# One tower of a Trainium2 kernel: bias ahead of the inner products, convolution parts between the outer products, one epsilon moved to ScalarE

## The chip, the cores and the metric

One Trainium2 chip; the kernel runs on 8 of its cores. Each core takes 4 of the 32 sequences and does the same work on its own data, so no core waits for another. The metric is device microseconds of the slowest core, the median over runs. The engines of a core are TensorE (PE; its weight loads are PEld), VectorE (DVE), ScalarE (ACT), GpSimd (POOL) and SyncE (SP, which only starts DMAs here).

## The reference

For each of 32 sequences (128 rows of width 1024), three blocks are added one after another. Cut to what matters:

```
h  = s4d_kernel(x)                       # 128 rows x 1024
y  = layernorm(h) @ Win.T + bin          # rows of width 128
for layer in range(4):                   # "the tower"
    z = silu(layernorm(y) * ln1_w + ln1_b)
    z = long convolution of z along the rows with powers of a complex number per channel, real part
    y = y + z * scl
    z = layernorm(y) * ln2_w + ln2_b
    z = silu(z @ W1.T + b1) @ W2.T + b2  # 128 -> 512 -> 128
    y = y + z
h  = h + layernorm(y) @ Wout.T + bout
h  = h + experts(layernorm(h))           # base 1024 x 1024 product plus top-2 of 8 low-rank experts
```

All is float32. The change touches the tower alone.

## The kernel before, in words

The program has four parts in time: the S4D kernel and the projection (to about 99 us of the profile), the tower (99 to 163 us), the output product of the tower (163 to 183 us, woven with the last tower work), and the base and expert products of the 4 sequences (to the end). Every engine has its own instruction stream, written out by hand in Python; engines meet only through semaphores, and an engine that waits holds up everything behind it in its stream.

**The tower's pipeline.** A tower item k is one layer of one sequence: `seqs[k]` gives sequence `c = k % 4`, layer `lay = k // 4` and buffer `u = k % 2`; there are 16 items. `slots(run)` calls each engine's `slot(t, stage)` for t = 0 to 18, with `stage[q] = t - q` the item that is in its q-th stage. So in slot t four items are under way, one of each sequence:

- stage 0: first norm. VectorE takes the row statistics (`statistics`, `aggregate`), adds epsilon to the variance (`ve`, L976), GpSimd raises it to the power -0.5 (`rs`, L485), VectorE normalises (`xn`, L954), TensorE transposes it (`turned(k, 0)`, L1286), ScalarE applies weight, bias and Silu (`act_s`, L676).
- stage 1: convolution. It is rewritten as two real recurrences: `uc` (VectorE, L971) and `us` (GpSimd, L481) are products of `act_s` with cosines and sines; two scans (`scan_c` L982, `scan_s` L986), and two products (L990, L994), all on VectorE; then TensorE adds the two parts to the stream (L1327 and L1332, two passes each), which ends with `t_conv`.
- stage 2: second norm, like stage 0 with w = 1; the transpose is `turned(k, 1)` and ScalarE writes `zb` (L668).
- stage 3: TensorE forms four inner products with W1 (`hidden`, L1296, two passes each), ScalarE applies Silu to each (`hid`, L656; each waits for a pair of products), TensorE adds the bias b2 (L1301, a product over one row, two passes) and the four outer products with W2 (`unhidden`, L1304, two passes each), which end with `t_w2`.

Each sequence's running stream y lies in a PSUM bank of its own (`STREAM`) and is accumulated there by TensorE. One `ve` and one `rs` instruction serve both norms of a slot (two columns). The item that enters stage 0 in slot t had its previous layer in stage 3 in slot t - 1. For the first four items the stream still has to be copied into PSUM (L1325, two more passes in the slots 1 to 4), and stage 0 reads `res` in SBUF.

**Other work in the same slots.** ScalarE rounds a chunk of the later weights (`leading`, L645, 0.69 us) after `hid`; GpSimd subtracts it from the original one slot later (`rest_chunk`, L467, two SBUF inputs, 1.57 us) right after `rs`. In the slots 16 and 17 the final norm of the first two sequences is woven in: `front_statistics(0)` (L1020, behind slot 16's normalisation on VectorE, waits for `t_w2` of item 13, which is stage 3 of slot 16), GpSimd's `rsf` (L471), `front_norm(0)` (L1033), `front_turned(0)` (L1347), `front_z(0)` (L685, writes `zf` and `zh`), and `zl` (L1038). In slot 18 TensorE does `front_wout(0)` and `front_wout(1)` between the inner and the outer products of item 15; VectorE adds the result to `kt` (L1046), ScalarE rounds it (`xh`, L693), VectorE forms the rest (`xl`, L1067), and the first base product (L1369) waits for `xl`.

The order of one slot before is, on TensorE: inner products, bias, four outer products, first convolution part, `turned(stage[2], 1)`, second convolution part, `turned(stage[0], 0)`. On ScalarE: `hid` x4, `leading`, `zb`, `act_s`. On VectorE: statistics (stage 0's item first), aggregates, `uc`, `ve`, `scan_c`, `scan_s`, the two products, `xn` of the second norm, `xn` of the first. On GpSimd: `us`, `rs`, `rest_chunk`.

Of the kernel before, what the change touches and what calls it, by code (L numbers as in the profile page):

```python
# [12 lines left out]
ALU = mybir.AluOpType  # L13
ACT = mybir.ActivationFunctionType
# [6 lines left out]
D = 128  # L21
NL = 4
FC = 4
# [15 lines left out]
EPS = 1e-5  # L39
# [23 lines left out]
STREAM = (2, 3, 6, 7)  # L63
# [25 lines left out]
def wait(eng, semaphore, value):  # L89

    if value > 0:
        eng.wait_ge(semaphore, value)
# [36 lines left out]
def normed(stage):  # L129

    w = [q // 2 for q in (0, 2) if stage[q] is not None]
    return slice(w[0], w[-1] + 1) if w else None


def build_program(nc, x1, x2, params, vecs_in, bin_in, win_t, w1_t, w2_t, b2_in, wout_t, wcat_t, bbase_in,
                  lora_b, out):
    with ExitStack() as ctx:
# [20 lines left out]
        b2 = held(ctx, "b2", [1, NL, D])  # L158
# [4 lines left out]
        ident = held(ctx, "ident", [P, P])  # L163
        over_l = held(ctx, "over_l", [P, P])
        ones = held(ctx, "ones", [1, P])
# [11 lines left out]
        psum = ctx.enter_context(nc.psum_tensor("psum", [P, 8, 512], F32))  # L177
# [329 lines left out]
        def _(act):  # L507
# [137 lines left out]
                nc.scalar.copy(dst, src).then_inc(w_hi, 1)  # L645

            def slot(t, stage):
                k = stage[3]
                if k is not None:
                    c, lay, u = seqs[k]  # L650
                    wait(act, t_w2, k - 1)
                    for f in range(FC):
                        bank, at = hidden_at(f)

                        act.wait_ge(t_w1, FC * k + f // 2 * 2 + 2)
                        a(hid[:, u, f], psum[:, bank, at:at + H], ACT.Silu, bias=vec(B1 + lay * FC + f)).then_inc(t_hid, 1)  # L656
                if t == 2:

                    act.wait_ge(w_sum, 2)
                    a(wsum[:, LATE_COLUMNS], psum[:, LATE_BANK, :], ACT.Copy, scale=float(L)).then_inc(w_sums, 1)  # L660
                for i in leading_in(t):
                    leading(i)
                k = stage[2]
                if k is not None:
                    c, lay, u = seqs[k]
                    act.wait_ge(t_tp[1], k + 1)
                    wait(act, t_w1, FC * (k - 1))
                    a(zb[:, u], psum[:, 1, 0:H], ACT.Identity, bias=vec(LN2B + lay),  # L668
                      scale=vec(LN2W + lay)).then_inc(t_s[1], 1)
                k = stage[0]  # L670
                if k is not None:
                    c, lay, u = seqs[k]
                    act.wait_ge(t_tp[0], k + 1)
                    wait(act, t_us, k - 1)
                    wait(act, t_uc, k - 1)
                    a(act_s[:, u], psum[:, 0, 0:H], ACT.Silu, bias=vec(LN1B + lay),  # L676
                      scale=vec(LN1W + lay)).then_inc(t_s[0], 1)
                if t == LAST_PAIR0 + 1:
                    front_z(0)
# [17 lines left out]
            for c in range(C):  # L697
                u = c % 2
# [15 lines left out]
        def _(dve):  # L714
# [242 lines left out]
            def slot(t, stage):  # L957
                norms = [(stage[q], q // 2) for q in (0, 2) if stage[q] is not None]
                k = stage[1]
                for n in norms:  # L960

                    if n[1] or t == 0 or t >= C:
                        statistics(*n)
                for n in norms:
                    aggregate(*n)
                if k is not None:
                    c, lay, u = seqs[k]
                    if k == 0:
                        dve.wait_ge(s_tab, 2)
                    dve.wait_ge(t_s[0], k + 1)  # L970
                    tt(uc[:, u], act_s[:, u], cos_t[:, lay], ALU.mult).then_inc(t_uc, 1)  # L971
                w = normed(stage)
                if w is not None:
                    for k_, w_ in norms:
                        dve.wait_ge(t_mv[w_], k_ + 1)
                    ts(ve[:, t % 2, w], mv[:, t % 2, w, 1], EPS, None, ALU.add).then_inc(t_ve, 1)  # L976
                if k is not None:
                    modulus = cols[:, 6, lay:lay + 1].broadcast_to([P, H])
                    dve.wait_ge(t_uc, k + 1)

                    wait(dve, t_conv, k - 1)
                    v.tensor_tensor_scan(scan_c[:, u], modulus, uc[:, u], cols[:, 12, lay:lay + 1], ALU.mult,  # L982
                                         ALU.add).then_inc(t_sc, 1)
                if k is not None:
                    dve.wait_ge(t_us, k + 1)
                    v.tensor_tensor_scan(scan_s[:, u], modulus, us[:, u], cols[:, 13, lay:lay + 1], ALU.mult,  # L986
                                         ALU.add).then_inc(t_ss, 1)
                if k is not None:
                    dve.wait_ge(t_sc, k + 1)
                    tt(scan_c[:, u], scan_c[:, u], cos_s[:, lay], ALU.mult).then_inc(t_mc, 1)  # L990
                    if k == 0:
                        dve.wait_ge(s_tab, 3)
                    dve.wait_ge(t_ss, k + 1)
                    tt(scan_s[:, u], scan_s[:, u], sin_s[:, lay], ALU.mult).then_inc(t_ms, 1)  # L994
                if t + 2 < C:

                    for b in range(NB - 1):
                        block_residual(b, [t + 2])
                if t == LAST_PAIR0 + 1:
                    front_norm(0)  # L1000
                for n in reversed(norms):
                    normalise(t, *n)
                if t == LAST_PAIR0 + 2:
                    front_zl(0)
                    front_x0(0, 0)
                    front_xl(0, 0)
                    front_x0(0, 1)
                    front_x0(1, 1)
                if t + 1 < C:

                    block_residual(NB - 1, [t + 1])
                    statistics(t + 1, 0)
                if t == LAST_PAIR0:
                    front_statistics(0)
# [140 lines left out]
        def _(pe):  # L1155
# [132 lines left out]
            def hidden(k):  # L1288
                c, lay, u = seqs[k]
                pe.wait_ge(t_s[1], k + 1)  # L1290
                for f in range(FC):
                    bank, at = hidden_at(f)
                    if f % 2 == 0:

                        wait(pe, t_hid, FC * (k - 1) + f + 2 if k else 0)
                    mm(psum[:, bank, at:at + H], w1[:, lay, f * P:(f + 1) * P], zb[:, u], start=True,  # L1296
                       stop=True).then_inc(t_w1, 1)

            def unhidden(k):
                c, lay, u = seqs[k]  # L1300
                mm(psum[:, STREAM[c], 0:D], ones[:], b2[:, lay], start=False, stop=False, skip_group_check=True)  # L1301
                for f in range(FC):
                    pe.wait_ge(t_hid, FC * k + f + 1)
                    ins = mm(psum[:, STREAM[c], 0:D], hid[:, u, f], w2[:, lay, f], start=False, stop=(f == FC - 1),  # L1304
                             skip_group_check=True)
                ins.then_inc(t_w2, 1)

            def slot(t, stage):
                k = stage[3]
                if k is not None:  # L1310
                    hidden(k)
                    if t == LAST_PAIR0 + 2:
                        front_wout(0)

                        pe.wait_ge(t_hid, FC * NL * C)
                        front_wout(1)
                    unhidden(k)
                k = stage[1]
                if k is not None:
                    c, lay, u = seqs[k]  # L1320
                    if lay == 0:

                        pe.wait_ge(s_res, FREED[c])
                        wait(pe, w_sums, 2 if STREAM[c] == LATE_BANK else 0)
                        mm(psum[:, STREAM[c], 0:D], ident[:], res[:, c], start=True, stop=False, skip_group_check=True)  # L1325
                    pe.wait_ge(t_mc, k + 1)
                    mm(psum[:, STREAM[c], 0:D], scan_c[:, u], ident[:], start=False, stop=False, skip_group_check=True)  # L1327
                if stage[2] is not None:
                    turned(stage[2], 1)
                if k is not None:  # L1330
                    pe.wait_ge(t_ms, k + 1)
                    mm(psum[:, STREAM[c], 0:D], scan_s[:, u], ident[:], start=False, stop=True, skip_group_check=True).then_inc(t_conv, 1)  # L1332
                if stage[0] is not None:
                    turned(stage[0], 0)
                if t < 2:
                    late_means(2 + t)
                if t == LAST_PAIR0 + 1:
                    front_turned(0)
# [160 lines left out]
```

## Time and profile before

| | |
|---|---|
| runs | 243.65 us median (243.56 to 244.12) |
| profiled execution | 243.53 us; its span 241.7 us on the slowest core |
| spans of the cores | 240.5 to 241.7 us |
| granted TensorE clock | 0.975 to 0.986 by core; 1.00 from 98.5 to 183.3 us |
| busy share of the span | PE 86%, DVE 83%, ACT 53%, POOL 36% |
| chain that ended last | PE 56%, DVE 21%, ACT 16% |
| tower, 119.7 to 159.1 us | 39.4 us: PE busy 36.9, DVE 35.1, POOL 32.6, ACT 28.0 |

The span runs from the first to the last instruction of a core; the rest of the execution's time (1.8 us) lies around it. A busy share is the share of time in which an engine has an instruction in hand, waiting for a port included. A float32 product is two passes (two MATMUL rows); passes overlap, so a pass is recorded with 0.275 us though one can begin every 0.11 us.

### The profile page before, as it was taken

Reading aid. Unit: us, or ns where it says so; the run is one execution under the profiler, and the core shown is the slowest. Engines: PE = TensorE matmul, PEld = TensorE weight load, DVE = VectorE, ACT = ScalarE, POOL = GpSimd, SP = SyncE. Lnnn points to the kernel's source line nnn. Section 1 sums busy time; section 2 is a strip of 40 time slices with the busy share of each in tenths; the row PEclk is TensorE's granted clock in tenths of the full one; section 3 lists DMA queues with packets and bytes.
Section 4 is the critical chain, followed back from the end, with each engine's and each line's share of the span. In section 5 each row is a group of like instructions: output and inputs, shape, how many; then the busy total and the mean of one; then the engine's idle time right before and its main releaser. Section 6 shows DMA issues by size and latency. Waiting matters only on the chain.

```text
span 241.7 us, 4435 instructions; the slowest of 8 cores (240.5 to 241.7 us)
## 1 busy us (share of the span) xinstructions
PE 207.4 (86%) x1566; PEld 177.1 (73%) x1566; DVE 200.7 (83%) x524; ACT 128.9 (53%) x321; POOL 86.2 (36%) x131
## 2 busy tenths in 40 slices
PE   0559992689899999778899999988999999999992
PEld 0533572679899897435787778776889989899892
DVE  3988799999999994899999889884679976686762
ACT  3499999199666657346577677656234210301000
POOL 4988000000000001158787788779032040140400
PEclk9999999599999999999999999999999999999997
DMA  4999970000000000000000000000000110201002
GB/s 109 291 315 324 307 299 1 0 0 3 3 0 3 3 0 4 1 0 0 0 3 1 3 0 0 4 1 0 0 3 0 59 30 0 88 0 63 26 0 87
DMA packets 5719, 12.27 MB, mean 51 GB/s; under 512 B 577, under 2 KB 3521, under 8 KB 5186
## 3 DMA queue, kind: packets, MB, share of 16 engines
q1 hardware_dynamic: 5698, 12.00, 15.7%
q8 instruction: 12, 0.20, 0.3%
q14 instruction: 9, 0.07, 0.1%
HBM read 9.90 MB, written 2.10 MB: 50 GB/s over the span
## 4 chain that ended last, share of the span: by engine, by line
PE 56%; DVE 21%; ACT 16%; issue 4%; DMA 1%; DVEq 0%
PE psum L1369 6%; PE psum L1371 6%; PE psum L1370 6%; PE psum L1304 6%; PE psum L1296 6%; PE psum L1233 4%; PE psum L1234 4%; ACT zb L668 3%; PE psum L1249 2%; PE psum L1301 2%; DVE res L886 2%; DVE far_d L835 2%; DVE much_d L305 2%; PE psum L1261 2%; DVE fine_d L308 2%
## 5 line engine op out<-in xcount | busy, mean ns | idle before, releaser
L1233 PE MATMUL psum<-much_d,fine_d 128*64 128x64 f32 x256 | 32.5, 230 | 4.8 <-DVE much_d L865 4.7
L1369 PE MATMUL psum<-wbh,xh 128*128 128x324 f32 (+1 forms) x96 | 33.4, 348 | 0.0
L1371 PE MATMUL psum<-wbh,xl 128*128 128x324 f32 (+1 forms) x96 | 32.5, 339 | 0.0
L1370 PE MATMUL psum<-wbl,xh 128*128 128x324 f32 (+1 forms) x96 | 32.5, 338 | 0.0
L1234 PE MATMUL psum<-much_d,fine_d 128*64 128x64 f32 x256 | 31.9, 228 | 0.0
L1233 PEld LDWEIGHTS psum<-much_d,fine_d 128*64 128x64 f32 x256 | 26.1, 143 | 6.2 <-DVE much_d L865 5.4
L615 ACT ACTIVATE kt<-psum 64x256 f32<-64x256 f32 (+1 forms) x32 | 19.0, 594 | 17.2 <-PE psum L1234 16.9
L441 POOL TENSOR_TENSOR rsk<-rsk,powers 128x3 f32<-128x3 f32 (+1 forms) x2 | 1.4, 716 | 74.3 <-DVE rsk L879 74.3
L1234 PEld LDWEIGHTS psum<-much_d,fine_d 128*64 128x64 f32 x256 | 26.2, 144 | 0.0
L467 POOL TENSOR_TENSOR wbl<-wraw,wbh 128x580 fp32r<-128x580 f32 x16 | 24.8, 1550 | 0.0
L656 ACT ACTIVATE hid<-psum,vecs 128x128 f32<-128x128 f32 x64 | 18.2, 368 | 7.5 <-PE psum L1296 7.5
L1296 PE MATMUL psum<-zb,w 128*128 128x128 f32 x128 | 18.4, 287 | 3.5 <-ACT zb L668 3.5
L1166 PE MATMUL psum<-wraw,over_l 128*128 128x512 f32 (+1 forms) x48 | 19.1, 547 | 2.5 <-DMA wraw<-wcat_t 2.5
L305 DVE TENSOR_TENSOR much_d<-xw,far_d 128x512 f32<-128x512 f32 x32 | 20.6, 684 | 0.1
L308 DVE TENSOR_TENSOR fine_d<-tab_d 128x512 f32<-128x512 f32 x32 | 20.6, 683 | 0.0
L1296 PEld LDWEIGHTS psum<-zb,w 128*128 128x128 f32 x128 | 15.5, 191 | 6.9 <-ACT zb L668 6.9
L1371 PEld LDWEIGHTS psum<-wbh,xl 128*128 128x128 f32 x96 | 18.0, 188 | 1.4
L1369 PEld LDWEIGHTS psum<-wbh,xh 128*128 128x128 f32 x96 | 18.1, 189 | 1.3
L1370 PEld LDWEIGHTS psum<-wbl,xh 128*128 128x128 f32 x96 | 18.1, 188 | 1.3
L1304 PE MATMUL psum<-w,hid 128*128 128x128 f32 x128 | 18.5, 288 | 0.0
L1304 PEld LDWEIGHTS psum<-w,hid 128*128 128x128 f32 x128 | 15.5, 191 | 1.9
L502 POOL TENSOR_TENSOR rso<-rso,powers 128x1 f32<-128x1 f32 x4 | 2.6, 647 | 39.5 <-DVE rso L1091 39.5
(248 smaller groups left out, 516.1 us busy)
## 6 DMA issues: line engine op xcount, KB each, us to landing
wraw<-wcat_t SPq DMA_DIRECT2D x4, 1160.0 KB, 15.1
w<-w_t SPq DMA_DIRECT2D x2, 1024.0 KB
out<-h SPq DMA_DIRECT2D x8, 162.0 KB, 3.7
out<-h SPq DMA_DIRECT2D x4, 188.0 KB, 2.6
winm<-win_t SPq DMA_DIRECT2D x1, 512.0 KB, 6.5
woraw<-wout_t SPq DMA_DIRECT2D x1, 512.0 KB, 13.4
lbraw<-lora_b SPq DMA_DIRECT2D x1, 512.0 KB, 12.9
bbase<-bbase_in SPq DMA_DIRECT2D x1, 512.0 KB, 14.8
```

The costliest lines, as they stand in the source:

```text
L305: yield tt(dst.rearrange("p h (a c) -> p h a c", c=C), xw[:, part, t, :].unsqueeze(2).broadcast_to(wide_x), far[:, part, :, t].rearrange(" ...
L308: yield tt(dst.rearrange("p h (b a) -> p h b a", a=8), near[:, part, 0, t].unsqueeze(2).broadcast_to(wide_p), near[:, 1 - part, 1, t].unsq ...
L467: tt(wbl[:, k, n], wraw[:, k, n], wbh[:, k, n].bitcast(F32), ALU.subtract).then_inc(w_lo, 1)
L615: ins = a(dst, src, ACT.Copy)
L1166: ins = mm(psum[:, bank, 0:cols_.stop - cols_.start], over_l[:], wraw[:, k, cols_], start=(k == 0), stop=(k == A - 1))
L1233: mm(o, fine_d[:, s % DB, 0, h], much, start=True, stop=False)
L1234: ins = mm(o, fine_d[:, s % DB, 1, h], much, start=False, stop=True)
L1296: mm(psum[:, bank, at:at + H], w1[:, lay, f * P:(f + 1) * P], zb[:, u], start=True, stop=True).then_inc(t_w1, 1)
L1304: ins = mm(psum[:, STREAM[c], 0:D], hid[:, u, f], w2[:, lay, f], start=False, stop=(f == FC - 1), skip_group_check=True)
L1369: mm(dst, xh[:, u, k, :], wbh[:, k, o:o + n], start=(k == 0), stop=False)
L1370: mm(dst, xh[:, u, k, :], wbl[:, k, o:o + n], start=False, stop=False)
L1371: return mm(dst, xl[:, u, k, :], wbh[:, k, o:o + n], start=False, stop=(bank == 4 and k == A - 1))
```

## The change

Four edits, all in the tower's `slot` functions:

1. TensorE adds the bias b2 at the start of the slot, ahead of the inner products, and no longer between inner and outer products.
2. TensorE does outer products 0 and 1, then both convolution parts, then `turned(stage[2], 1)`, then outer products 2 and 3, then `turned(stage[0], 0)`.
3. VectorE takes the statistics and aggregates of the second norm ahead of those of the first.
4. Epsilon is added by ScalarE as the first instruction of its slot (it waits for both aggregates) and no longer by VectorE between `uc` and `scan_c`.

```
# ScalarE, first in slot(t, stage)
+                w = normed(stage)
+                if w is not None:
+                    for k, w_ in [(stage[q], q // 2) for q in (0, 2) if stage[q] is not None]:
+                        act.wait_ge(t_mv[w_], k + 1)
+                    wait(act, t_rs, t - 1)
+                    a(ve[:, t % 2, w], mv[:, t % 2, w, 1], ACT.Copy, bias=EPS).then_inc(t_ve, 1)
# VectorE
-                for n in norms:                    # statistics, then again for aggregates
+                for n in reversed(norms):
...
-                w = normed(stage)
-                if w is not None:
-                    for k_, w_ in norms:
-                        dve.wait_ge(t_mv[w_], k_ + 1)
-                    ts(ve[:, t % 2, w], mv[:, t % 2, w, 1], EPS, None, ALU.add).then_inc(t_ve, 1)
# TensorE
-            def unhidden(k):
+            def outer(k, pieces):
                 c, lay, u = seqs[k]
-                mm(psum[:, STREAM[c], 0:D], ones[:], b2[:, lay], start=False, stop=False, skip_group_check=True)
-                for f in range(FC):
+                for f in pieces:
                     pe.wait_ge(t_hid, FC * k + f + 1)
                     ins = mm(psum[:, STREAM[c], 0:D], hid[:, u, f], w2[:, lay, f], start=False, stop=(f == FC - 1),
                              skip_group_check=True)
-                ins.then_inc(t_w2, 1)
+                if FC - 1 in pieces:
+                    ins.then_inc(t_w2, 1)
             def slot(t, stage):
+                last, k = stage[3], stage[1]
+                if last is not None:
+                    c, lay, u = seqs[last]
+                    mm(psum[:, STREAM[c], 0:D], ones[:], b2[:, lay], start=False, stop=False, skip_group_check=True)
+                    hidden(last)
                     if t == LAST_PAIR0 + 2:
                         front_wout(0)
                         pe.wait_ge(t_hid, FC * NL * C)
                         front_wout(1)
-                    unhidden(k)
+                    outer(last, (0, 1))
                 if k is not None:
...
                     pe.wait_ge(t_mc, k + 1)
                     mm(psum[:, STREAM[c], 0:D], scan_c[:, u], ident[:], start=False, stop=False, skip_group_check=True)
+                    pe.wait_ge(t_ms, k + 1)
+                    mm(psum[:, STREAM[c], 0:D], scan_s[:, u], ident[:], start=False, stop=True, skip_group_check=True).then_inc(t_conv, 1)
                 if stage[2] is not None:
                     turned(stage[2], 1)
-                if k is not None:
-                    pe.wait_ge(t_ms, k + 1)
-                    mm(psum[:, STREAM[c], 0:D], scan_s[:, u], ident[:], start=False, stop=True, skip_group_check=True).then_inc(t_conv, 1)
+                if last is not None:
+                    outer(last, (2, 3))
                 if stage[0] is not None:
                     turned(stage[0], 0)
```

## Rows read from the trace of the kernel before

**Rows 1.** Chain that ended last, slots 5 and 15: start us, us, what

```profile
119.72 0.47 ACT zb L668
...
155.13 0.47 ACT zb L668
```

**Rows 2.** Timeline, one tower slot, PE and ACT: start us, us, engine, line

```profile
133.57 0.27 PE L1286 MATMUL psum<-ident,xn 128*128 128x128 f32 x1
...
133.88 0.46 ACT L668 ACTIVATE zb<-psum,vecs 128x128 f32<-128x128 f32 x1 [0.52 <-PE psum L1286]
...
134.24 0.45 ACT L676 ACTIVATE act_s<-psum,vecs 128x128 f32<-128x128 f32 x1
...
134.39 1.16 PE L1296 MATMUL psum<-zb,w 128*128 128x128 f32 x8 [0.21 <-ACT zb L668]
...
135.20 1.14 ACT L656 ACTIVATE hid<-psum,vecs 128x128 f32<-128x128 f32 x4 [0.51 <-PE psum L1296]
...
135.48 0.48 PE L1301 MATMUL psum<-b,ones 1*128 1x128 f32 x2
...
135.89 1.16 PE L1304 MATMUL psum<-w,hid 128*128 128x128 f32 x8
```

**Rows 3.** Timeline, the same slot, DVE and POOL

```profile
134.10 0.30 DVE L943 BATCH_NORM_STATS2 st<-psum 128x6 f32<-128x128 f32 x1 [0.26 <-PE psum L1332]
...
134.32 0.30 DVE L948 BATCH_NORM_AGGREGATE mv<-st 128x2 f32<-128x6 f32 x2
...
134.76 0.56 POOL L481 TENSOR_TENSOR us<-act_s,turn_t 128x128 f32<-128x128 f32 x1 [0.52 <-ACT act_s L676]
134.93 0.42 DVE L976 TENSOR_SCALAR ve<-mv 128x2 f32<-128x2 f32 x1
...
135.26 0.47 DVE L982 TENSOR_TENSOR_SCAN scan_c<-cols,uc 128x128 f32<-128x128 f32 x1
135.43 0.80 POOL L485 TENSOR_TENSOR rs<-ve,powers 128x2 f32<-128x2 f32 x1
...
136.20 1.57 POOL L467 TENSOR_TENSOR wbl<-wraw,wbh 128x580 fp32r<-128x580 f32 x1
...
136.22 0.28 DVE L994 TENSOR_TENSOR scan_s<-scan_s,sin_s 128x128 f32<-128x128 f32 x1
136.42 0.72 DVE L954 TENSOR_SCALAR xn<-psum,mv,rs 128x128 f32<-128x128 f32 x2
```

**Rows 4.** Groups by line and shape: count | busy us, mean ns | idle before

```profile
L976 DVE TENSOR_SCALAR ve<-mv 128x1 f32<-128x1 f32 x4 | 0.6, 148 | 0.1
```

**Rows 5.** Timeline, slot 4's first transpose, which TensorE waited for

```profile
116.35 0.33 PE L1286 MATMUL psum<-ident,xn 128*128 128x128 f32 x1 [0.48 <-DVE xn L954]
```

**Rows 6.** Timeline, slot 16, DVE and POOL

```profile
159.56 0.56 POOL L481 TENSOR_TENSOR us<-act_s,turn_t 128x128 f32<-128x128 f32 x1 [0.53 <-ACT act_s L676]
...
159.84 0.56 DVE L982 TENSOR_TENSOR_SCAN scan_c<-cols,uc 128x128 f32<-128x128 f32 x1
...
160.08 0.67 POOL L485 TENSOR_TENSOR rs<-ve,powers 128x1 f32<-128x1 f32 x1
...
160.72 1.51 POOL L467 TENSOR_TENSOR wbl<-wraw,wbh 128x580 fp32r<-128x580 f32 x1
160.88 1.50 DVE L994 TENSOR_TENSOR scan_s<-scan_s,sin_s 128x128 f32<-128x128 f32 x1
...
162.30 0.40 DVE L954 TENSOR_SCALAR xn<-psum,mv,rs 128x128 f32<-128x128 f32 x1
162.62 0.48 DVE L1020 BATCH_NORM_STATS2 bsf<-psum 128x6 f32<-128x128 f32 x2
```

**Rows 7.** Timeline, slot 17 to the first base product

```profile
166.13 0.27 PE L1286 MATMUL psum<-ident,xn 128*128 128x128 f32 x1
...
166.79 0.56 ACT L685 ACTIVATE zf<-psum,vecs 128x256 f32<-128x256 f32 x1
...
172.18 0.69 DVE L1067 TENSOR_TENSOR xl<-kt,xh 128x512 fp32r<-128x512 f32 x1 [0.68 <-ACT xh L693]
...
173.01 0.48 PE L1369 MATMUL psum<-wbh,xh 128*128 128x512 f32 x1
```

More of the change, by code:

```diff
@@ L959, in slot @@
                 k = stage[1]
-                for n in norms:
+                for n in reversed(norms):
                     if n[1] or t == 0 or t >= C:
                         statistics(*n)
-                for n in norms:
+                for n in reversed(norms):
                     aggregate(*n)
@@ L1305, in unhidden @@
                              skip_group_check=True)
-                ins.then_inc(t_w2, 1)
+                if FC - 1 in pieces:
+                    ins.then_inc(t_w2, 1)
             def slot(t, stage):
-                k = stage[3]
-                if k is not None:
-                    hidden(k)
+                last, k = stage[3], stage[1]
[3 more added lines that the diff above has]
+                    hidden(last)
                     if t == LAST_PAIR0 + 2:
@@ L1316, in slot @@
                         front_wout(1)
-                    unhidden(k)
-                k = stage[1]
+                    outer(last, (0, 1))
                 if k is not None:
@@ L1327, in slot @@
                     mm(psum[:, STREAM[c], 0:D], scan_c[:, u], ident[:], start=False, stop=False, skip_group_check=True)
+                    pe.wait_ge(t_ms, k + 1)
+                    mm(psum[:, STREAM[c], 0:D], scan_s[:, u], ident[:], start=False, stop=True, skip_group_check=True).then_inc(t_conv, 1)
                 if stage[2] is not None:
                     turned(stage[2], 1)
-                if k is not None:
-                    pe.wait_ge(t_ms, k + 1)
-                    mm(psum[:, STREAM[c], 0:D], scan_s[:, u], ident[:], start=False, stop=True, skip_group_check=True).then_inc(t_conv, 1)
+                if last is not None:
+                    outer(last, (2, 3))
                 if stage[0] is not None:
```

## The prediction

> **What bounds the kernel now.** I read the chain of work that ended last first. From slot 5 to slot 15 of the tower it repeats one pattern: `zb`, inner products, bias, outer products, first convolution part, `turned(…, 1)`, `zb`. Its first and last `zb` of the ten slots lie 35.41 us apart, so a slot takes 3.541 us [rows 1]. Then I read the timeline of one such slot, TensorE and ScalarE apart from VectorE and GpSimd [rows 2, 3]. Three marks are used below: T, the start of the transpose `turned(…, 1)`; H, the first pass of the inner products; S, the start of `act_s`.
>
> Before, TensorE is one loop. `zb` starts 0.31 us after T (133.57 to 133.88) and lasts 0.46, and H follows 0.05 later. Eight passes are 1.16 us, of which the last one's own 0.275 overlaps the next work: from first to last start they take 0.89, six steps of 0.11 and a first one of 0.22, because the engine had stood still. The bias is dear: it starts 0.20 after the last inner pass (135.28 to 135.48), and the outer products start 0.41 later and again with a first step of 0.22 [rows 2]. Then come 0.89 of outer passes, two convolution passes and the transpose at 0.11 each: 0.31 + 0.51 + 0.89 + 0.20 + 0.41 + 0.89 + 0.33 = 3.54. So only while `zb` is made does TensorE idle, and a bias put there costs little.
>
> VectorE is nearly as full. What the reader is to see in [rows 3] is that `ve` takes 0.42 us though one column alone takes 0.148 [rows 4]: it ends at 135.35, just as GpSimd's `us` ends at 135.32. `ve` spent most of its time waiting behind `us`. The scan behind it would have waited there too. Slot 16 shows it: with a short `ve`, `scan_c` starts during `us` (159.84) and ends 0.28 after `us` (160.12) [rows 6], against 0.41 after it in an ordinary slot (135.73 against 135.32).
>
> **TensorE's new order (edits 1 and 2).** Start at T. The outer products 2 and 3 are four passes, T + 0.11 to T + 0.44; `turned(…, 0)` is at T + 0.55; `act_s` follows it as `zb` follows its own, S = T + 0.86. The bias comes at T + 0.75 and 0.96 and the inner products at T + 1.16 by the same 0.20 and 0.41; `zb` is ready at T + 0.82, earlier. So H = T + 1.16 = S + 0.30; before it was S + 0.15. The bias still costs its 0.6 us; what it gains is that it lies under `zb` and under `hid`. From H: the first `hid` starts 0.81 later (134.39 to 135.20), lasts 0.37, and the outer product can start at H + 1.23. TensorE is free at H + 1.0, so there is a new wait of 0.23, where the bias was the cover. Outer 0 restarts with a step of 0.22, outer 1 needs the second `hid`, 0.27 after the first, and passes at about H + 1.59 and 1.70. Four convolution passes and the transpose give the next T = H + 2.25. Sum: 2.25 + 1.16 = 3.41 us.
>
> The bounds: 3.38 if outer 1 doesn't wait; and with every operand that comes within 0.05 us of its turn (second `hid`, both convolution parts, the transpose) late enough to cost a restart of up to 0.11, 3.41 + 3 × 0.11 = 3.74. The convolution parts and `xn` are ready by the next paragraph just in time, so I stay near the low end.
>
> **The VectorE and GpSimd loop (edits 3 and 4).** From S: `us` ends at S + 1.08 (134.24 to 135.32). `scan_c` then ends 0.28 later, the last product (L994) starts 0.49 after that end (135.73 to 136.22) and `xn` 0.20 after that: S + 2.05, where it was S + 2.18 [rows 3]. So removing 0.42 us of VectorE work gives 0.13, because the port wait moves to the scan. `xn` ends 0.40 later, and a transpose that TensorE waited for has its start 0.06 after `xn`'s end and takes 0.33 and not 0.27 [rows 5]; its effective T is S + 2.56 at most, 2.55 taken. The next S is 0.86 later: 3.41 us. Two loops come out equal, so I take 3.42 for the slot, 0.12 less than 3.541.
>
> `ve` on ScalarE is hidden. The last outer pass ends at T + 0.72, statistics start at T + 0.77, and aggregates end 0.52 after that (134.10 to 134.62 [rows 3]), T + 1.29, when `act_s` ends at T + 1.31. No two-column ScalarE copy is in the trace; it costs more than nothing and less than the 0.45 of a 128x128 one [rows 2]. Even at 0.45 it ends near T + 1.80, before `us` ends (T + 1.94), so `rs` starts when `us` ends, and before `hid` is due (H + 0.81 = T + 1.97). The cover is 0.1 to 0.3 us; without it `rs` and `hid` slip by what is over. Statistics in the new order cost nothing: `t_conv` now comes before `t_w2`.
>
> **The first slots.** In slot 0 the chain is VectorE alone, and the 0.15 of `ve` [rows 4] with its gap is gone, 0.2. In the slots 2 and 3 the scan gains 0.13 each. So slot 4's `turned(…, 0)` at 116.35 [rows 5] comes 0.47 earlier, 115.88. There the new order takes back: bias and inner products behind it begin at 115.88 + 0.05 + 0.61 = 116.54; T follows 2.25 later plus two passes of L1325, 119.01, and S of slot 5 at 119.87. Before it was 119.72 + 0.36 = 120.08 [rows 1, 2]. Gain 0.21.
>
> Eleven slots lead to S of slot 16: 11 × 0.12 = 1.33, together 1.54 us.
>
> **The last slots, where edit 2 costs.** In slot 16 `front_statistics(0)` waits for `t_w2` of that slot's own stage 3. Before, the outer products were long done and it started 0.32 after `xn` (162.30 to 162.62) [rows 6]. Now outer 2 and 3 stand behind `turned(…, 1)`: T is `xn`'s start + 0.51, the last pass ends 0.72 later, so it starts 1.27 after `xn`, 0.95 late. Behind it on VectorE stand slot 17's statistics, for which ScalarE's `ve` and behind that `hid` wait, and `front_norm`, all 0.95 later, and slot 17's `xn`. Some of that was slack: `turned(…, 1)` of slot 17 stood behind the outer products at 166.13 [rows 7], and now starts at about 166.51, then four outer passes, then the two transposes for `zf`, last one at 167.17. `zf` starts 0.32 later, 167.49, against 166.79 [rows 7]: 0.70 lost. From there `zl`, `front_wout` and the chain to `xl` move along. In slot 18 the bias is out from between `front_wout` and the outer products, 0.5 to 0.6 us less on TensorE, but that buys nothing: `xl` ends at 172.87 and the first base product starts at 173.01, so its own input is as late as TensorE [rows 7]. After that TensorE is busy nearly throughout and the shift stays to the end.
>
> **Sum.** -1.54 + 0.70 = -0.84 us. On the profiled execution (243.53; span 241.7, 1.8 around it) that is 242.7; the median of the runs is 0.12 above it, so 242.8 us.
>
> **Rivals.**
>
> *GpSimd takes the port first.* In slot 16 L994 starts 0.16 after L467 and takes 1.50 us, until L467 is done; in the ordinary slot it starts 0.02 after and takes 0.28 [rows 3, 6]. L467 starts when `rs` ends, so an `rs` that ends earlier against the scans lets GpSimd in first in every slot. L994 then ends 1.22 late, nothing covers it, and twelve slots cost 14.6 us: 257 us. It decides where L467 comes between 0.02 and 0.16 ahead of L994. For it: `ve` from ScalarE lets `rs` start earlier, as in slot 16. Against it: before, `rs` starts 0.30 before `scan_c` ends, now (straight after `us`) 0.32; both move together, so two columns should again take about 0.50 after `scan_c`'s end (135.73 to 136.23), and slot 16's one column 0.35. Chance 0.10.
>
> The Trainium skill (SBUF — State Buffer, Who interferes with whom) has this as a rule: a VectorE instruction with two SBUF inputs and a GpSimd one that reads SBUF exclude each other, and whichever issues first holds the pair for the whole instruction. By it slot 16's 1.50 would be had in each slot where L467 gets in first, 257 us as above. The trace agrees with its 1.50 and its 0.42 of `ve`; the 0.28 at 0.02 behind L467 shows that the start in the trace isn't yet the grant.
>
> *Waits on TensorE.* The new order meets four operands nearly at their turn. If three cost a restart, the slot is 3.74, 0.20 longer than before: +2.2, less 0.2, plus 0.7, 246.3 us. It is slower from a slot of 3.54 + 0.02 on. For it: the 0.22 first steps [rows 2]. Against: VectorE's side comes out just in time. Chance 0.13.
>
> *No change to be measured.* A slot of 3.46 to 3.54: the steady gain and the 0.70 at the end cancel, 243.0 to 244.1. The loop sums above have an error of 0.05. Chance 0.29.
>
> *More.* The slot at 3.38 and the end's 0.70 half hidden: -1.54 - 0.44 + 0.35, 242.0 us. Chance 0.15.
>
> **How the numbers follow.** The forecast has 0.33. Its own range, a slot of 3.41 to 3.45, is 242.6 to 243.0. A measurement of this kernel tells about 0.3% (0.73 us) from no change: faster means under 242.92. Faster: 0.33 and 0.15, 0.48; same 0.29; slower 0.23. The range of 8 in 10 leaves out the port case, half of the TensorE case and little below: 241.8 to 245.5.
>
> **What would show it.** Right: `zb` every 3.42 us; no TensorE idle ahead of L1296 but about 0.2 ahead of L1304; `scan_c` ends 0.28 after `us`; L994 at 0.28 us in slots 4 to 15; `bsf` 1.27 after slot 16's `xn`; first base product 0.8 earlier. Wrong: L994 at 1.5 us in ordinary slots; `rs` starting well after `us`, so a late `ve`; idle ahead of L1327, L1332 or L1286; `bsf` on time.

## The result and the profile after

The changed kernel takes 243.35 us (median of 12 runs, 242.97 to 243.76) against 243.72 us (12 runs) for the kernel before: ratio 0.9983, 95% interval 0.9975 to 0.9991. That is 0.4 us less: the interval leaves out 1, but the change is inside the 0.3% that this text calls no change. The forecast, 242.8 us, had 0.84 us less. In the runs of the last four experiments below, cores 0 to 3 had a granted clock of about 0.95 and cores 4 to 7 of about 0.975, in the kernel before as well, so those four have no ratio and are given by the spans of cores 4 to 7.

Spans vary by more than this from run to run (240.4 to 241.5 us over the cores of one run, at a mean granted clock of 0.970 to 0.982), so the marks below are counted within one trace from slot 0's first statistics (L943 before, L950 after). These are from core 1 in both traces:

| mark, us after slot 0's first statistics | before | after | moved | forecast |
|---|---|---|---|---|
| `act_s` of item 4 | 19.31 | 19.12 | -0.19 | -0.21 |
| `act_s` of item 15 | 58.26 | 56.99 | -1.27 | -1.54 |
| `zf` | 66.02 | 65.46 | -0.56 | -0.84 |
| end of `zl` | 67.82 | 67.52 | -0.30 | -0.84 |
| first base product | 72.24 | 71.95 | -0.29 | -0.84 |
| transposes of the fourth sequence | 121.21 | 120.90 | -0.31 | -0.84 |

A slip of numbering in the prediction has to be said first: item k's `act_s` comes at the end of slot k. The transpose at 116.35 [rows 5] is slot 3's last one and `act_s` at 120.08 is slot 4's; the prediction calls them slot 4's and slot 5's. Its sums are about these instructions and don't change. The heading of [rows 5] has the same slip.

The chain that ended last in the changed kernel (core 5), first and last of ten slots; columns as in [rows 1]:

```profile
119.59 0.41 PE psum L1315 x2
120.00 0.66 PE psum L1298 x4
120.74 0.38 ACT hid L663
121.16 0.75 PE psum L1305 x4
...
154.01 0.41 PE psum L1315 x2
```

Where `zb` stood in the chain [rows 1], `hid` stands now, with the bias (L1315) ahead of the inner products (L1298). A slot takes 34.42 / 10 = 3.442 us.

One slot of it on all engines, to be held against [rows 2, 3]:

```profile
133.27 0.48 PE L1315 MATMUL psum<-b,ones 1*128 1x128 f32 x2
133.38 0.46 ACT L683 ACTIVATE act_s<-psum,vecs 128x128 f32<-128x128 f32 x1
133.49 0.30 DVE L955 BATCH_NORM_AGGREGATE mv<-st 128x2 f32<-128x6 f32 x2
133.69 1.16 PE L1298 MATMUL psum<-zb,w 128*128 128x128 f32 x8
133.82 0.20 ACT L654 ACTIVATE ve<-mv 128x2 f32<-128x2 f32 x1
...
133.92 0.56 POOL L481 TENSOR_TENSOR us<-act_s,turn_t 128x128 f32<-128x128 f32 x1 [0.55 <-ACT act_s L683]
134.20 0.56 DVE L984 TENSOR_TENSOR_SCAN scan_c<-cols,uc 128x128 f32<-128x128 f32 x1
134.44 0.81 POOL L485 TENSOR_TENSOR rs<-ve,powers 128x2 f32<-128x2 f32 x1
134.50 1.14 ACT L663 ACTIVATE hid<-psum,vecs 128x128 f32<-128x128 f32 x4 [0.47 <-PE psum L1298]
...
134.92 0.75 PE L1305 MATMUL psum<-w,hid 128*128 128x128 f32 x4
...
135.22 1.58 POOL L467 TENSOR_TENSOR wbl<-wraw,wbh 128x580 fp32r<-128x580 f32 x1
135.24 0.28 DVE L996 TENSOR_TENSOR scan_s<-scan_s,sin_s 128x128 f32<-128x128 f32 x1
135.44 0.72 DVE L961 TENSOR_SCALAR xn<-psum,mv,rs 128x128 f32<-128x128 f32 x2
135.50 0.39 PE L1331 MATMUL psum<-ident,scan_c 128*128 128x128 f32 x2
...
135.95 0.28 PE L1288 MATMUL psum<-ident,xn 128*128 128x128 f32 x1
136.06 0.61 PE L1305 MATMUL psum<-w,hid 128*128 128x128 f32 x4
...
136.26 0.46 ACT L675 ACTIVATE zb<-psum,vecs 128x128 f32<-128x128 f32 x1
```

Read it with the prediction's marks. H is 133.69 and S 133.38: 0.31 apart. `hid` starts 0.81 after H and outer 0 at H + 1.23. `us` ends at 134.48 and `scan_c` at 134.76, 0.28 later. `xn` starts at S + 2.06 and T is 135.95, H + 2.26. `ve` lasts 0.20 us on ScalarE and ends 0.42 ahead of `rs`. L996 still starts 0.02 after L467 and takes 0.28.

The end of the tower in the changed kernel, against [rows 6, 7]:

```profile
159.19 1.51 POOL L467 TENSOR_TENSOR wbl<-wraw,wbh 128x580 fp32r<-128x580 f32 x1
159.35 1.50 DVE L996 TENSOR_TENSOR scan_s<-scan_s,sin_s 128x128 f32<-128x128 f32 x1
...
160.77 0.40 DVE L961 TENSOR_SCALAR xn<-psum,mv,rs 128x128 f32<-128x128 f32 x1
...
162.03 0.49 DVE L1022 BATCH_NORM_STATS2 bsf<-psum 128x6 f32<-128x128 f32 x2 [0.87 <-PE psum L1305]
...
163.76 0.55 POOL L485 TENSOR_TENSOR rs<-ve,powers 128x1 f32<-128x1 f32 x1
...
165.65 1.41 POOL L467 TENSOR_TENSOR wbl<-wraw,wbh 128x580 fp32r<-128x580 f32 x1
165.96 0.56 ACT L692 ACTIVATE zf<-psum,vecs 128x256 f32<-128x256 f32 x1 [0.21 <-PE psum L1352]
...
167.02 1.00 DVE L1040 TENSOR_TENSOR zl<-zf,zh 128x256 fp32r<-128x256 f32 x1 [2.14 <-ACT zh L692]
167.02 1.59 POOL L457 TENSOR_TENSOR lbl<-lbraw,lbh 128x256 fp32r<-128x256 f32 x2
...
172.44 0.47 PE L1374 MATMUL psum<-wbh,xh 128*128 128x512 f32 x1 [0.38 <-DVE xl L1069]
```

`bsf` starts 1.26 after slot 16's `xn` (0.32 before) and now waits 0.87 us for the outer products. What the prediction lacks is in the two rows at 167.02: `zl` and GpSimd's first `lbl` quarter start together and `zl` takes 1.00 us. The same two rows of the kernel before show that it was held up there too, for less long:

```profile
167.59 1.59 POOL L457 TENSOR_TENSOR lbl<-lbraw,lbh 128x256 fp32r<-128x256 f32 x2
167.84 0.75 DVE L1038 TENSOR_TENSOR zl<-zf,zh 128x256 fp32r<-128x256 f32 x1 [2.39 <-ACT zh L685]
```

In both, `zl` ends 1.00 us after the quarter's start, though it starts 0.25 after the quarter before and together with it now. That points to `zl`'s end being set not by `zf` but by GpSimd's row of instructions (`rs`, two `lbl` quarters, one `wbl` chunk, the next `lbl` quarter), and that row starts with slot 17's `rs`. The kernels below with a wait for the `lbl` quarters and with the old end order test it. "The port" in what follows is the access to SBUF on which VectorE and GpSimd were seen to hold each other up: the same product takes 0.28 or 1.50 us [rows 3, 6].

### The profile page after: what moved, and what is told of

Same layout as the page of the kernel before. It is cut to its first block, busy times and chain, and to the rows that moved or that the text cites. A ratio compares the mean times of both kernels' runs of the same rounds, so it can differ in the third digit from the quotient of the medians.

```text
span 241.5 us, 4438 instructions; the slowest of 8 cores (240.4 to 241.5 us)
## 1 busy us (share of the span) xinstructions
PE 208.3 (86%) x1566; PEld 178.7 (74%) x1566; DVE 198.9 (82%) x506; ACT 133.3 (55%) x339; POOL 85.7 (35%) x131
## 4 chain that ended last, share of the span: by engine, by line
PE 49%; DVE 30%; ACT 12%; issue 6%; DMA 1%; POOL 0%; ACTq 0%; DVEq 0%
PE psum L1374 7%; PE psum L1376 6%; PE psum L1375 6%; PE psum L1305 6%; DVE much_d L305 5%; DVE fine_d L308 5%; PE psum L1298 3%; PE psum L1235 3%; PE psum L1236 2%; DVE res L893 2%; PE psum L1315 2%; ACT hid L663 2%; DVE far_d L842 2%; PE psum L1288 2%; PE psum L1405 1%
## 5 line engine op out<-in xcount | busy, mean ns | idle before, releaser
L467 POOL TENSOR_TENSOR wbl<-wraw,wbh 128x580 fp32r<-128x580 f32 x16 | 24.8, 1553 | 0.0
L1305 PE MATMUL psum<-w,hid 128*128 128x128 f32 x128 | 21.5, 291 | 1.4 <-ACT hid L663 0.5
L1305 PEld LDWEIGHTS psum<-w,hid 128*128 128x128 f32 x128 | 17.4, 191 | 4.2 <-ACT hid L663 4.2
L1298 PE MATMUL psum<-zb,w 128*128 128x128 f32 x128 | 18.5, 288 | 0.0
L1298 PEld LDWEIGHTS psum<-zb,w 128*128 128x128 f32 x128 | 15.5, 191 | 1.9
```

Of the source, the lines that this page charges most:

```text
L467: tt(wbl[:, k, n], wraw[:, k, n], wbh[:, k, n].bitcast(F32), ALU.subtract).then_inc(w_lo, 1)
```

## Experiments

The first eight kernels are compared with the kernel before on the same chip, by ratio; the last four by the spans of cores 4 to 7 (the median over the runs). "Mark" below is the first base product after slot 0's first statistics on core 1 (72.24 before, 71.95 changed), and "slot" the mean of the steady slots, which differs by up to 0.005 us between cores.

**Epsilon on ScalarE alone** (edit 4 on the kernel before).

```
+                    a(ve[:, t % 2, w], mv[:, t % 2, w, 1], ACT.Copy, bias=EPS).then_inc(t_ve, 1)   # ScalarE, first in its slot
-                    ts(ve[:, t % 2, w], mv[:, t % 2, w, 1], EPS, None, ALU.add).then_inc(t_ve, 1)  # VectorE
```

> The kernel before with edit 4 alone: epsilon on ScalarE. Theory (before, TensorE's own order sets the slot; what VectorE gives is only used in the first slots, where VectorE alone is the chain): the steady slot stays at 3.54 us, scan_c ends 0.28 after us, slot 5 starts about 0.45 us earlier, 243.3 us in all. Rival (VectorE's work sets the slot, it is busy 35 of 39 us): each of the 11 steady slots loses 0.13 to 0.33 us, 240 to 242 us.

Measured: ratio 0.9974 (0.9960 to 0.9987), slot 3.541 us, `act_s` of item 4 at 18.82 (before 19.31), mark 71.79. As the theory has it: 0.49 us in the first slots and nothing in the eleven others, though VectorE was rid of a `ve` of 0.42 us in each. The rival, VectorE's busy share, falls.

**The new orders alone** (edits 1, 2 and 3; epsilon stays on VectorE).

```
 # changed kernel, but
-                    a(ve[:, t % 2, w], mv[:, t % 2, w, 1], ACT.Copy, bias=EPS).then_inc(t_ve, 1)   # ScalarE
+                    ts(ve[:, t % 2, w], mv[:, t % 2, w, 1], EPS, None, ALU.add).then_inc(t_ve, 1)  # VectorE, after uc
```

> The changed kernel with epsilon back on VectorE: edits 1, 2 and 3 alone. Theory (in the new order act_s, us, scans, xn, transpose is a loop of its own, and with epsilon on VectorE it is 0.13 us longer): slot 3.56 to 3.57 us, together with the 0.95 us lost in slots 16 and 17 and nothing won in the first slots 244.8 to 245.3 us. Rival (TensorE's order alone sets the slot): 3.42 to 3.44 us, 243.6 to 243.9 us.

Measured: ratio 1.0065 (1.0048 to 1.0082), slower than before; slot 3.568 us, as the theory has it, mark 73.73. The expectation had nothing won in the first slots; they lost 0.24 us (`act_s` of item 4 at 19.55). In the timeline of core 0, where the granted clock was 0.62 from 117.0 to 121.5 us and all later marks come 1.3 us later than on core 1, `scan_c` ends 0.41 after `us` again, and two `act_s` show the slot:

```profile
122.30 0.56 POOL L481 TENSOR_TENSOR us<-act_s,turn_t 128x128 f32<-128x128 f32 x1 [1.91 <-ACT act_s L676]
122.80 0.47 DVE L982 TENSOR_TENSOR_SCAN scan_c<-cols,uc 128x128 f32<-128x128 f32 x1
...
153.86 0.46 ACT L676 ACTIVATE act_s<-psum,vecs 128x128 f32<-128x128 f32 x1
157.43 0.46 ACT L676 ACTIVATE act_s<-psum,vecs 128x128 f32<-128x128 f32 x1
```

So in the new order the loop over `act_s`, `us`, the scans and `xn` is a bound, and the 0.13 us that epsilon's move gives it are all needed: 3.568 - 3.442. Neither part has the gain of both: TensorE's order pays only with `ve` moved, and `ve` moved pays in the steady slots only with the order.

**Bias ahead alone** (edit 1 on the kernel before).

```
-            def unhidden(k):  # first line
-                mm(psum[:, STREAM[c], 0:D], ones[:], b2[:, lay], start=False, stop=False, skip_group_check=True)
             def slot(t, stage):
                 k = stage[3]
                 if k is not None:
+                    mm(psum[:, STREAM[c], 0:D], ones[:], b2[:, lay], start=False, stop=False, skip_group_check=True)
                     hidden(k)
```

> The kernel before with edit 1 alone: bias ahead of the inner products. Theory (the bias covered the wait for the first hid, which now stands free, and it outlasts zb): slot 3.49 us, 0.05 less, 243.0 to 243.2 us. Rival a (the bias's 0.61 us come off the slot): 2.93 us, 237 us. Rival b (it only moves): 3.54 us, 243.7 us.

Measured: slot 3.50 us, as the theory has it (0.04 less than before and not 0.61), but the time is not: ratio 1.0001 (0.9986 to 1.0016), mark 72.16. The trace says where: `act_s` of item 4 comes at 19.65, 0.34 later than before. At the start of slot 4 the bias now stands behind slot 3's last transpose, which waits for an `xn` of 1.11 us, and inner products that followed this transpose at once before are late by 0.5 us. The `xn` in the kernel before:

```profile
114.65 1.56 POOL L467 TENSOR_TENSOR wbl<-wraw,wbh 128x580 fp32r<-128x580 f32 x1
...
115.18 1.11 DVE L954 TENSOR_SCALAR xn<-res,mv,rs 128x128 f32<-128x128 f32 x1
```

The prediction's "the new order takes back" is this loss; the expectation had left it out.

**Bias back between the products** (edits 2, 3 and 4).

```
 # changed kernel, but the line
                    mm(psum[:, STREAM[c], 0:D], ones[:], b2[:, lay], start=False, stop=False, skip_group_check=True)
 # stands between hidden(last) and outer(last, (0, 1)), not ahead of hidden(last)
```

> The changed kernel with the bias back between inner and outer products: edits 2, 3 and 4 alone. Theory (the loop over act_s and VectorE sets the new slot, TensorE's own loop would be 3.31 to 3.44 us with the bias between): slot 3.44 us as in the changed kernel, 243.3 to 243.5 us. Rival (the bias under zb is what gains): slot 3.5 us or more, 244 us or more.

Measured: ratio 0.9971 (0.9957 to 0.9985), slot 3.438 us, mark 71.75, 0.2 us ahead of the changed kernel. The slot is as the theory has it, the time a little less than its 243.3 to 243.5. The steady slot doesn't need edit 1. The reading, which is argued and not shown apart, is that between the products the bias covers the wait for `hid`, and the `act_s` loop of 3.44 us remains. The 0.2 us are the first slots' again (18.95 against 19.12).

**All outer products together from slot 16 on.**

```
-                    outer(last, (0, 1))
+                    outer(last, (0, 1) if t < LAST_PAIR0 else range(FC))
...
-                if last is not None:
+                if last is not None and t < LAST_PAIR0:
                     outer(last, (2, 3))
```

> The changed kernel, but from slot 16 on all four outer products are ahead of the convolution parts, as before the change. Theory (in slot 16 the split makes the final norm's statistics wait for w2 behind the transpose, and GpSimd's chain rs, lbl, wbl, lbl carries all 0.95 us of it to zl): bsf starts 0.32 us after slot 16's xn and not 1.26, zl ends and the first base product starts 0.9 to 1.0 us earlier, 242.4 us. Rival (the prediction's 0.7 with slack behind it): 0.6 to 0.7 us. Rival b (the end stage has slack of its own): the time stays at 243.35.

Measured: ratio 0.9953 (0.9938 to 0.9968), mark 70.98, 0.97 us ahead of the changed kernel. `bsf` comes 0.96 earlier and starts 0.32 after `xn` again:

```profile
160.97 0.40 DVE L961 TENSOR_SCALAR xn<-psum,mv,rs 128x128 f32<-128x128 f32 x1
161.29 0.48 DVE L1022 BATCH_NORM_STATS2 bsf<-psum 128x6 f32<-128x128 f32 x2
...
166.25 0.73 POOL L457 TENSOR_TENSOR lbl<-lbraw,lbh 128x256 fp32r<-128x256 f32 x1
166.34 0.92 DVE L1040 TENSOR_TENSOR zl<-zf,zh 128x256 fp32r<-128x256 f32 x1 [2.23 <-ACT zh L692]
```

In the trace 0.88 of it is there at `zf` and all of it at the end of `zl` (0.98) and the mark, not 0.7: behind `zl` nothing is left of the slack that the prediction counted. The times alone don't tell this from 0.7, as the ratio is 0.73 us below the changed kernel's; the marks do. `zl` still ends 1.01 after the quarter's start.

**GpSimd behind VectorE's last product in slot 16.**

```
                 if t < 3:
                     pool.wait_ge(t_xn[0], t + 1)
+                if t == LAST_PAIR0:
+                    pool.wait_ge(t_ms, NL * C)
```

> The changed kernel, but in slot 16 GpSimd's rest_chunk also waits for VectorE's last product (L996). Theory (GpSimd's instruction with two SBUF inputs held the product up): the product takes 0.28 us and not 1.50, everything behind it up to the first base product comes 1.2 us earlier, 242.1 us. Rival (the product is slow for another reason, or the chain runs over something else): 1.50 us as it was, or no change at the first base product.

Measured: ratio 0.9934 (0.9911 to 0.9956), mark 70.71, 1.24 us ahead of the changed kernel. Adding a wait made the kernel faster:

```profile
158.80 0.67 POOL L485 TENSOR_TENSOR rs<-ve,powers 128x1 f32<-128x1 f32 x1
...
159.60 0.28 DVE L998 TENSOR_TENSOR scan_s<-scan_s,sin_s 128x128 f32<-128x128 f32 x1
...
159.95 1.42 POOL L467 TENSOR_TENSOR wbl<-wraw,wbh 128x580 fp32r<-128x580 f32 x1 [0.49 <-DVE scan_s L998]
```

The same instruction takes 1.50 us in slot 16 of the kernel before [rows 6] and of the changed one (159.35 above). Nothing but GpSimd's start was moved, so its start is what held the product up.

**The `lbl` quarters behind `zl`.**

```
+                if t == LAST_PAIR0 + 2:
+                    pool.wait_ge(f_zl, 1)
                 for i in quarters_in(t):
                     rest(i)
```

> The changed kernel, but in slot 18 GpSimd's two lbl quarters wait for zl. Theory (zl waits behind the first of them): zl takes 0.42 to 0.45 us and not 1.00, the first base product starts 0.55 us earlier, 242.8 us. Rival (zl's own length for 256 elements is 0.75 as before the change): 0.25 us.

Measured: ratio 0.9968 (0.9955 to 0.9981), mark 71.34, 0.61 us ahead of the changed kernel. By the ratio it is 0.36 us below the changed kernel; the two intervals overlap, so the mark is the better witness.

```profile
167.20 0.42 DVE L1042 TENSOR_TENSOR zl<-zf,zh 128x256 fp32r<-128x256 f32 x1 [2.14 <-ACT zh L694]
167.70 1.43 POOL L457 TENSOR_TENSOR lbl<-lbraw,lbh 128x256 fp32r<-128x256 f32 x2 [0.47 <-DVE zl L1042]
```

`zl` by itself takes 0.42 us; 0.58 of its 1.00 was the wait.

**Transpose of the first norm between outer products 2 and 3.**

```
 # kernel with the bias between, but
-                    outer(last, (2, 3))
+                    outer(last, (2,))
                 if stage[0] is not None:
                     turned(stage[0], 0)
+                if last is not None:
+                    outer(last, (3,))
```

> The changed kernel with the bias between inner and outer products and turned(stage[0], 0) between outer products 2 and 3. Sums of TensorE's starts and of the act_s loop as in the prediction give 3.31 and 3.21 us: slot 3.31, 242 us. Theory with the port (act_s now comes before the first norm's aggregates are done, uc comes after us has taken the port and waits for its end, and scan_c waits for uc): uc takes 0.4 to 0.6 us, scan_c ends 0.6 us after us and not 0.28, slot 3.5 us, 244 us or more.

Measured: ratio 1.0589 (1.0566 to 1.0612), 258.4 us, slot 4.69 us. Both expectations miss. `uc` is held behind `us` as the second had it (0.50 us), but another thing comes on top:

```profile
135.38 0.46 POOL L481 TENSOR_TENSOR us<-act_s,turn_t 128x128 f32<-128x128 f32 x1 [1.98 <-ACT act_s L683]
135.48 0.50 DVE L978 TENSOR_TENSOR uc<-act_s,turn_t 128x128 f32<-128x128 f32 x1
...
135.88 0.70 POOL L485 TENSOR_TENSOR rs<-ve,powers 128x2 f32<-128x2 f32 x1
...
136.54 1.53 POOL L467 TENSOR_TENSOR wbl<-wraw,wbh 128x580 fp32r<-128x580 f32 x1
136.79 1.44 DVE L992 TENSOR_TENSOR scan_c<-scan_c,cos_s 128x128 f32<-128x128 f32 x1
```

`scan_c` came later by the wait of `uc` while `rs` did not, so L467 starts 0.25 ahead of L992 and takes the port in every slot. That is the prediction's first rival in another kernel, at about its price: 257 us were worked out for the changed one.

**The same order, with GpSimd behind the last product.**

```
+                if t >= 3 and stage[1] is not None:
+                    pool.wait_ge(t_ms, stage[1] + 1)
```

> The interleaved kernel (258.4 us), with GpSimd's rest_chunk behind the last product of the same slot. Theory (GpSimd getting the port ahead of L992 was the whole 15 us): L992 back at 0.26 us, uc still about 0.5 us behind us, slot 3.45 to 3.50 us, 243.3 to 244.0 us. Rival (the order is slow in itself): above 250 us.

Measured: slot 3.512 us, L994 (the product L992 above) at 0.27 us, `uc` at 0.50; the spans of cores 4 to 7 have a median of 240.95 us against 241.8 before and 241.45 changed. One wait took back 1.17 us in each slot, so the port was the 15 us. The slot is 0.01 above the range that was given, and longer than the changed kernel's 3.442, since `uc` stands behind `us`: the sums over TensorE's starts alone (3.31) fall for good. That the kernel is all the same 0.5 us below the changed one comes from slot 16, where the same wait frees the last product: `act_s` of item 15 comes at 57.90, 0.91 later than in the changed kernel, and the mark at 71.72, 0.23 earlier.

**The changed kernel once more**, beside the last three.

> The changed kernel once more, beside the others: 0.3 to 0.4 us below the kernel before, and its first base product 0.3 us earlier after slot 0's statistics.

Measured: mark 71.95 on core 1, slot 3.442; cores 4 to 7 at 241.45 us against 241.8 before, 0.35 less.

**What the runs point to, together.** Bias between the products (ahead of the inner ones in slot 18 alone), outer products together from slot 16, both waits of GpSimd:

> The changed kernel with four things that the runs point to: bias between inner and outer products (first in slot 18 alone), all outer products together from slot 16 on, GpSimd's rest_chunk behind L996 in slot 16, the lbl quarters of slot 18 behind zl. Theory (the four losses stand in one chain and add up): first base product 0.2 + 0.95 + 1.2 + 0.2 to 0.5 us ahead of the changed kernel's, 240.4 to 240.9 us. Rival (they hide each other, since each was measured alone against the same chain): 1.2 to 1.5 us, 241.9 to 242.1 us.

Measured: mark 69.55, 2.40 us ahead of the changed kernel; cores 4 to 7 at 238.9 us against 241.8 before (medians of 8 and 11 runs). The four gains alone were 0.20, 0.97, 1.24 and 0.61, 3.02 in sum. `zl` gives its part whole (it takes 0.43 us); at `zf` the other three give 1.80 where alone they gave 0.23, 0.88 and 1.24, so 0.55 is hidden. Of it 0.33 stands at `bsf`: with slot 16 shorter, `bsf` waits 0.19 us for the outer products even when they are together. The other 0.22 lies between `bsf` and `zf`, and no run takes it apart. The theory, 2.55 to 2.85 ahead, is missed by 0.15 at the mark, and the rival, that they hide each other down to 1.2 to 1.5, falls. The timed gain of 2.9 us is 0.2 above what the mark shows against the kernel before (2.69).

**And GpSimd's chunks one slot later**, behind `xn` in slot 3, all four `lbl` quarters in slot 18:

```
-                if t < 3:
+                if t < 4:
                     pool.wait_ge(t_xn[0], t + 1)
...
-                if t > 0:
-                    for i in leading_in(t - 1):
+                if t > 1:
+                    for i in leading_in(t - 2):
```

> The combined kernel with GpSimd's rest_chunk one slot later throughout and behind xn in slot 3, so that it holds up neither uc nor xn of slot 3. Theory (port waits of 0.8 us each in the first slots, of which GpSimd gives about 0.5 back as us comes later): another 0.8 to 1.2 us, 239.4 to 240.0 us. Rival (GpSimd's later end holds up zl or the base products): nothing gained over the combined kernel.

Measured: mark 68.51, another 1.04 us; cores 4 to 7 at 237.8 us, 4.0 below the kernel before. The first slots give it: `act_s` of item 4 comes at 17.87, 1.08 earlier than in the combined kernel. `xn` of slot 3 takes 0.34 us where it took 1.11, and the `uc` ahead of it 0.41 where it took 1.07 in the changed kernel:

```profile
111.99 0.41 DVE L985 TENSOR_TENSOR uc<-act_s,turn_t 128x128 f32<-128x128 f32 x1
113.93 0.34 DVE L968 TENSOR_SCALAR xn<-res,mv,rs 128x128 f32<-128x128 f32 x1
114.34 1.42 POOL L467 TENSOR_TENSOR wbl<-wraw,wbh 128x580 fp32r<-128x580 f32 x1 [1.25 <-DVE xn L968]
```

## Why the prediction was partly right

The measured 243.35 us lies in the wide range, 241.8 to 245.5, and outside the forecast's own, 242.6 to 243.0. The slot, the first slots and the way to `zf` came as worked out or nearly; the way from `zf` on did not.

**What bounded the kernel before.** Right. Epsilon on ScalarE alone left the slot at 3.541; the bias moved alone gave 0.04 a slot and not its 0.6.

**TensorE's new order.** Right in its starts: `hid` at H + 0.81, outer 0 at H + 1.23, T at H + 2.26 (2.25). The way back to H took 1.18 and not 1.16.

**The VectorE and GpSimd loop.** Right as a mechanism: `scan_c` ended 0.28 after `us`, `xn` came at S + 2.06 (2.05), T at S + 2.57 (2.55), S 0.87 after T (0.86). The term that was mis-sized is "so I take 3.42 for the slot": it is 3.442. Each loop came out 0.02 to 0.03 short in steps read to 0.01, and the slot was used eleven times, so 0.02 became 0.25 us, a third of the forecast gain. The orders-only kernel (3.568) and the one with the bias between (3.438) show that the `act_s` loop sets the new slot. That TensorE's own loop is as long is the sum of its marks (2.26 + 1.18), which no run tested by shortening the `act_s` loop alone.

**`ve` on ScalarE.** Right; 0.20 us, cover left.

**The first slots.** Right: -0.19 against -0.21. Both terms were a little smaller than worked out: VectorE's chain gave 0.42 at `act_s` of item 3 (0.47 in the prediction), and the new order took 0.23 of it back (0.26). The bias accounts for 0.17 of that, by the kernel with the bias between (18.95 against 19.12).

**The last slots.** "Some of that was slack", 0.95 becoming 0.70, is the step that failed. Up to `zf` it holds: `act_s` of item 15 to `zf` took 7.76 us before and 8.47 after, 0.71 more. (That is a net figure: with the old end order these take 7.61, and with the bias ahead alone 7.63, so the split costs 0.86 up to `zf` and the bias's new place gives 0.13 to 0.15 back.) But `zl` didn't wait for `zf` alone. It ended behind a `lbl` quarter of GpSimd in both kernels, and GpSimd's instructions had no slack behind slot 17's `rs`. The whole 0.95 arrived, 0.97 at the end of `zl`, and the kernel with the old end order gave back 0.97 at the mark. The rows for it were in the trace before: a `zl` of 0.75 us beside a `lbl` quarter that started 0.25 earlier.

Sum: -0.84 forecast, 0.02 less in the first slots, 0.25 less in the eleven slots and 0.26 more at the end (0.96 for 0.70) are -0.31 us, as at the last mark, against -0.37 between the medians.

**The rivals.** The port did not turn in the ordinary slots; the argument against it held (0.02 again between L467 and L996). It turned in the interleaved kernel at 258.4 us, so the price was about right. But that who gets the port is decided by the recorded start, between 0.02 and 0.16 us, does not hold everywhere: `zl` was held up with a start within 0.02 us of the quarter's (1.00 us). For L994 no run has a start between the two. The waits on TensorE didn't come. The case of no measurable change came true in the time and not in its mechanism, as the slot is below its 3.46; the forecast of 242.8 was not met.

The Trainium skill (SBUF — State Buffer, Who interferes with whom) says that whichever instruction issues first has the shared pair for the whole instruction. The trace agrees: 1.50 and 0.28 us for the same product, depending on GpSimd's start alone. The prediction used the rule on L994, and not on `zl`, to which it applied as well. It also took the 0.42 us of `ve` as a case of two inputs, though `ve` reads one tensor; that wait and the one of slot 3's `xn` from `res` (1.11 us for 0.34) show that instructions with one tensor to read, beside per-row scalars, are held up here too.

## What to carry to other kernels

Before a cost is called slack, look for what else holds the next instruction: its duration against that of a like instruction elsewhere shows a wait that no "idle before" names. Where a short VectorE instruction that reads SBUF meets a long GpSimd one that reads it too, a semaphore that keeps the long GpSimd instruction behind the short critical one can be worth more than any reordering (1.24 us here for one line). And a gain per iteration that is the small difference of two long sums should be stated with the error of the sum times the number of iterations.

## What the runs showed of the hardware

- An instruction that is blocked for the port is recorded as running. The product L994 shows 0.28 or 1.50 us, `zl` 0.42, 0.75 or 1.00, `ve` 0.15 or 0.42, and none of the waits for the port is listed as idle time.
- The recorded start alone does not tell who gets the port. GpSimd's chunk started 0.02 ahead of L994 and lost (0.28 us), 0.16 ahead of it in slot 16 and won (1.50), 0.25 ahead of L992 in the interleaved kernel and won (1.44). But the `lbl` quarter started together with `zl` and won (1.00 us for 0.42). In the cases of L994, the product before it was still running when the chunk started. In slot 16 the chunk started 0.03 after that product and was served ahead of L994; in an ordinary slot it started 0.16 after it and L994 was served first.
- Not only instructions with two inputs in SBUF are held up: `xn` from `res` in SBUF takes 1.11 us beside a GpSimd chunk and 0.34 without. `xn` from PSUM is not: two take 0.72 us while a chunk runs [rows 3].
- A blocked product of 128 columns ends about 0.15 us after GpSimd's instruction (162.38 against 162.23 in slot 16 of the kernel before, 138.23 against 138.07 in the interleaved kernel).
